# AdaLN attention and mixture-of-experts block: the gate's modulation apart from shift and scale, and three transposes and products moved in TensorE's order

## What was changed

The load of the early weights (shift, scale and gate of the attention, 192 KB) is split: shift and scale come first (128 KB), and the gate's 64 KB are issued behind the load of `late` (Wq, Wk, Wv and small weights), ahead of the second sequence. TensorE forms shift and scale first, then does the transposes of the first sequence's norm, and then the gate's product, into the other bank of `t_ps`. ScalarE moves the gate's columns out by an activation of their own, between the first sequence's `ht` and the first projection's eviction. In the units u = 2 and u = 4 the transposes of the next sequence's norm stand behind the unit's first scores, no longer ahead of them. The values of the last sequence move from the first to the second half step of u = 6, on TensorE and in VectorE's eviction.

```diff
-    VALUES_AT = {(1, 0): 0, (3, 0): 1, (HB * 2, HT - 1): 2, (U - 2, 0): 3}
+    VALUES_AT = {(1, 0): 0, (3, 0): 1, (HB * 2, HT - 1): 2, (U - 2, HT - 1): 3}
...
-            sp.dma_start(early_sb[:, B:B + 3 * D], early[:, B:B + 3 * D]).then_inc(early_in, 16)
+            sp.dma_start(early_sb[:, B:B + 2 * D], early[:, B:B + 2 * D]).then_inc(early_in, 16)
             sp.dma_start(late_sb[:], late).then_inc(late_in, 16)
+            sp.dma_start(early_sb[:, B + 2 * D:B + 3 * D], early[:, B + 2 * D:B + 3 * D]).then_inc(early_gate_in, 16)
             load_x(1)
...
-                act.activation(cols[:, SA:GA + 1], t_ps[0][:, 0:3 * B].rearrange("p (m b) -> p m b", m=3), ACT.Copy,
+                act.activation(cols[:, SA:CA + 1], t_ps[0][:, 0:2 * B].rearrange("p (m b) -> p m b", m=2), ACT.Copy,
                                scale=0.5).then_inc(cols_ready, 1)
...
             attention_columns()
             ht_make(0)
+            act.wait_ge(modulation_mm, 2)
+            act.activation(cols[:, GA], t_ps[1][:, 0:B], ACT.Copy, scale=0.5).then_inc(gate_cols_ready, 1)
             q_split_hi(0)
...
-            dve.wait_ge(cols_ready, 1)
+            dve.wait_ge(gate_cols_ready, 1)
             gate_columns(0, GA)
...
-                    dve.wait_ge(modulation_mm, 2)
+                    dve.wait_ge(modulation_mm, 3)
...
+                elif n == 1:
+                    pe.wait_ge(gate_cols_ready, 1)
                 for k in range(T):
                     i = pe.transpose(t_ps[n % 2][:, k * P:(k + 1) * P], p_sb[:, n % T, k * P:(k + 1) * P], ident[:])
...
-            modulation(t_ps[0], (SA, CA, GA))
+            modulation(t_ps[0], (SA, CA))
             n_transposes(0, 0, HT)
             pe.wait_ge(late_in, 16)
             pe.matmul(q_ps[:, 0:D], wq, wk, start=True, stop=True).then_inc(g_ready, 1)
             n_transposes(0, HT, T)
+            pe.wait_ge(early_gate_in, 16)
+            modulation(t_ps[1], (GA,))
             q_project(0)
             for u in range(U + 1):
                 b, first = u // HB, u % HB == 0
                 for i in range(HT):
+                    if u < U:
+                        scores(HT * u + i)
                     if i == 0 and first and 0 < b < B - 1:
                         n_transposes(b + 1)
-                    if u < U:
-                        scores(HT * u + i)
                     if u:
                         p_transposes(HT * (u - 1) + i)
```

## The program it belongs to

```python
mod = (silu(c) @ wmod).reshape(4, 6, 1, 128)
sa, ca, ga, sb, cb, gb = (mod[:, i] for i in range(6))   # shift, scale, gate, twice
ga = (2 * (ga >= 0) - 1) * maximum(abs(ga), 0.25)        # gb likewise
h = layernorm(x) * (1 + ca) + sa
x = x + ga * attention(h, Wq, Wk, Wv)                    # softmax(q k^T / sqrt(128)) v
h = layernorm(x) * (1 + cb) + sb
return x + gb * (shared_expert(h) + top2_experts(h))     # gelu, biases, router softmax
```

## Baseline

| what | us |
|---|---|
| median of three runs | 169.23 |
| time of the profiled execution | 167.82 |
| span of its profile | 165.9 |
| busy in the span: PE (TensorE) | 157.8 |
| busy: DVE (VectorE) | 142.4 |
| busy: ACT (ScalarE) | 132.9 |
| busy: POOL (GpSimd) | 48.0 |

### One profiled run, no edit

One profiled execution on the slowest core, in us unless ns is written; L12 is line 12 of the kernel. 1 busy time (PEld: TensorE's weight loads), 2 busy tenths in 40 slices (PEclk: granted clock), 3 DMA queues, 4 the chain that ended last, 5 costly groups with the idle time before them and its releaser, 6 DMA issues. The chain is left out here.

```text
span 165.9 us, 3011 instructions
## 1 busy us (share of the span) xinstructions
PE 157.8 (95%) x818; PEld 124.4 (75%) x818; DVE 142.4 (86%) x391; ACT 132.9 (80%) x251; POOL 48.0 (29%) x60
## 2 busy tenths in 40 slices
PE   7899999998999999899999999999999999999992
PEld 5556688986988876677778877788888888888860
DVE  2798957967898999989689999989999998989842
ACT  3437967898595996899898878899988889988842
POOL 6346066838995202109405800000000000000000
PEclk9999999999999999999999999999999999999999
DMA  5993000000001781049300010188011780010001
GB/s 134 299 424 119 4 0 0 2 4 0 0 0 39 205 276 53 0 143 304 124 0 2 0 63 0 42 267 252 9 65 38 232 296 5 0 65 0 0 4 63
DMA packets 8897, 14.66 MB, mean 88 GB/s; under 512 B 1208, under 2 KB 3664, under 8 KB 8624
## 3 DMA queue, kind: packets, MB, share of 16 engines
q1 hardware_dynamic: 8736, 14.46, 26.6%
q10 hardware_dynamic: 144, 0.00, 0.0%
HBM read 12.63 MB, written 1.84 MB: 87 GB/s over the span
## 5 line engine op out<-in xcount | busy, mean ns | idle before, releaser
L601 ACT ACTIVATE p_sb<-bank,late_sb 128x512 f32<-128x512 f32 x72 | 49.0, 681 | 4.8 <-PE bank L990 4.5
L939 DVE TENSOR_TENSOR t_lo<-pt_sb,t_hi 128x512 fp32r<-128x512 f32 x64 | 43.7, 684 | 2.5 <-ACT t_hi L613 2.4
L613 ACT ACTIVATE t_hi<-pt_sb 128x512 fp32r<-128x512 f32 x64 | 40.2, 628 | 6.2 <-DVE pt_sb L931 5.8
L988 PE MATMUL bank<-t_hi,w_hi 128*128 128x512 f32 x72 | 29.3, 407 | 1.5 <-DVE t_lo L939 1.2
L988 PE MATMUL bank<-h_hi,w_hi 128*128 128x512 f32 x72 | 28.7, 398 | 0.0
L990 PE MATMUL bank<-h_hi,w_lo 128*128 128x512 f32 x72 | 28.3, 393 | 0.0
L990 PE MATMUL bank<-t_hi,w_lo 128*128 128x512 f32 x72 | 28.2, 392 | 0.0
L989 PE MATMUL bank<-t_lo,w_hi 128*128 128x512 f32 x72 | 28.2, 392 | 0.0
L989 PE MATMUL bank<-h_lo,w_hi 128*128 128x512 f32 x72 | 28.1, 391 | 0.0
L931 DVE TENSOR_TENSOR pt_sb<-p_sb,w_sb 128x512 f32<-128x512 f32 x32 | 21.9, 685 | 1.1 <-ACT p_sb L601 0.5
L931 DVE TENSOR_TENSOR pt_sb<-p_sb,wb_even 128x512 f32<-128x512 f32 x32 | 21.9, 684 | 0.5 <-ACT p_sb L601 0.4
(11 more groups left out here) (134 smaller groups left out, 239.2 us busy)
## 6 DMA issues: line engine op xcount, KB each, us to landing
wb_even<-wt_dram SPq DMA_DIRECT2D x16, 256.0 KB, 5.4
w_sb<-wt_dram SPq DMA_DIRECT2D x16, 256.0 KB, 5.3
w_sb<-w SPq DMA_DIRECT2D x2, 1152.0 KB, 8.6
x_sb<-x SPq DMA_DIRECT2D x3, 256.0 KB, 4.9
wt_dram<-wst_t SPq DMA_DIRECT2D x12, 64.0 KB
out<-x_sb SPq DMA_DIRECT2D x3, 256.0 KB, 2.7
early_sb<-early SPq DMA_DIRECT2D x2, 192.0 KB, 3.7
x_sb<-x SPq DMA_DIRECT2D x2, 128.0 KB, 2.2
```

The costliest lines, as they stand in the source:

```text
L601: act.activation(act_sb[:, K % SL], hid_ps[K % AHEAD][:], ACT.Gelu, bias=b1[:, k // HC, k % HC:k % HC + 1]).then_inc(gelu_ready, 1)
L613: act.activation(t_hi[:, K % SL], src[:, K % SL], ACT.Copy).then_inc(t_hi_ready, 1)
L939: dve.tensor_tensor(t_lo[:, K % SL], src[:, K % SL], full(t_hi[:, K % SL]), ALU.subtract).then_inc(t_lo_ready, 1)
L988: pe.matmul(ps, lhs[0], rhs[0], start=start, stop=False)
```

## Expected

TensorE's expert products, almost without a gap from about 57 us, stay unchanged; only loads and attention before them move. Start 0, u = 2 0.4 and u = 6 0.3 sum to 0.7 us saved: 168.5 us, range 166.9 to 170.2.

## Measured

Change in run time: -0.58%.

The changed kernel takes 167.68 us (median of 20 runs, 166.5 to 168.78), the kernel before 169.3 us in the same comparison (167.26 to 171.0). The ratio is 0.9942, with a 95% interval of 0.9918 to 0.9965: about 1.0 us less. Medians are of all runs and ratios of the runs in the fast state alone, so a ratio need not be the quotient of the two medians beside it. In a later comparison on another chip it was 0.9953 (0.9926 to 0.9981).

The account below looks back on a forecast made before the run.

Parts of the forecast that it names:

- u = 2: Attention unit where TensorE sat 0.30 us for GpSimd's norm: scores first bring the context about 0.4 us sooner.
- u = 4: Attention unit where the transposes did not wait: scores first were expected to give nothing.
- u = 6: Attention unit where the last values waited 0.78 us: only VectorE's 0.28 us wait for the context surely saved, counted as 0.3.
- the risk named: Attention: `ht` of third and fourth sequence later, ScalarE hands 0.5 us on twice; with 0.3 us lost at start, 169.8 us.
- ScalarE's wait for the second row maximum: Last values' move: this 1.01 us wait shrinks by one eviction, about 0.7 us, and may pass some on.
- The start: Loads and first products: earlier weights against an added gate product and ScalarE instruction ahead of the first projection, counted 0.
- the second sequence would come as before: Start: VectorE's next work waits for the second sequence, behind which the same bytes lie as before; no gain counted.
- the 0.2 that the prediction had: Start: with 128 KB in place of 192, the early weights should land about 0.2 us sooner.
- two, as the prediction had it: Start: two products fewer ahead of the first transposes; with earlier weights, the first `ht` may come 0.2 us earlier.

## Afterwards

### Why the prediction was right

The prediction was 0.7 us saved, 168.5 us in a range of 166.9 to 170.2; measured were 167.68 us and, by the ratio 0.9942, about 1.0 us saved (0.6 to 1.4 by its interval).

**Main cause: TensorE's new order in two units of the attention (pairs of query tiles, numbered by u; here u = 2 and u = 6) saves 0.84 us between the profiles of before and after, and all of it reaches the end.** With the order alone changed, and the loads and the gate's product as before, the kernel took 0.9929 of the time before (0.9893 to 0.9964). The stretch from TensorE's first product of values to the residual that VectorE adds in u = 2 fell from 7.78 to 7.29 us, the one from the residual of u = 5 to that after the attention from 17.66 to 17.31; what follows took 109.6 us in both. From the first values to the end it was 150.7 to 150.8 us in all four profiles with both moves, and 151.6 in the two with neither.

**u = 2: said 0.4 us, measured 0.36 to 0.49.** Before, TensorE sat idle until GpSimd had finished the norm that it was to transpose; now scores, whose inputs are there, fill that time. So the context begins 5.22 us after the first values' product (20.95 - 15.73) and no longer 5.71 (19.99 - 14.28): the 0.30 us of idle time, and the overlap of products that follow without a stop (the scores begin at 17.92, 0.16 us before the transposes ahead of them end, at 17.48 + 0.60). VectorE waits about as long for the context as before (0.94 us after 1.02), only earlier: it has no work that could have set the end instead, so TensorE's gain comes through whole. How large it is depends on how late GpSimd is: in a third profile with the old order in u = 2 (that of the kernel with only the last values moved) the wait for the norm was 0.17 us and not 0.30, and the stretch 7.65 us and not 7.78. Against that one the new order's 7.29 saves 0.36, so the two moves together are worth 0.7 to 0.84 us by these profiles.

**u = 4: said nothing, and nothing it was.** The stretch from the residual of u = 2 to that of u = 5 is 16.55 us in both. But the risk named, that ScalarE's `ht` comes later and hands the delay on, was real: the `ht` made of the later transposes came 0.54 us later (7.03 us after the residual of u = 2, and 6.49 before). ScalarE had 0.73 us of waiting for a row maximum three instructions on, and 0.19 of it is left. The delay fell into that slack.

**u = 6: said 0.3 us of the 0.78 us that TensorE waited, measured 0.35.** The last values no longer wait for the router's product to be read from the PSUM bank that both use, and the context of that unit begins 1.02 us sooner (3.44 us after the residual of u = 5, and 4.46 before). The residual behind it begins only 0.35 us sooner, because VectorE is the limit there: it loses its 0.28 us wait for the context, the only one that it has in that unit, and instructions without a wait overlap a little more. The prediction had ScalarE's wait for the second row maximum perhaps pass some gain on: ScalarE gets it 0.59 us sooner and waits 0.62 us for it in place of 1.01, which adds nothing to the end. With this move alone the stretch was 17.31 us, the same as in the whole change.

**The start: said 0, and the profiles show no gain; one step of it was off.** That the second sequence would come as before, since the same bytes lie ahead of it, is not what the profiles show: its statistics began at 7.4, 7.6 and 8.4 us with the load split and at 6.5 to 7.3 in five profiles with one load. Part of this is one more load to issue: SyncE issues the loads in turn, about 0.47 us apart, and that of the second sequence went out at 3.07 to 3.08 us in the three and at 2.58 to 2.60 in the five. What the rest is stays open. With the start of the change alone the late sequence held the first row maximum back by up to 0.8 us (the scores ended at 8.95, it began at 9.72); in the two profiles of the whole change the scores were late themselves (10.35 and 10.55, it began at 10.47 and 10.60), and it cost 0.1 us at most. Against that the first weights came at 4.5 to 4.65 us, with 4.4 to 5.6 in the five with one load, so that the 0.19 us of the first pair of profiles, near the 0.2 that the prediction had, may be luck. One product fewer stands ahead of the first transposes, not two, as the prediction had it: the trace shows each product as two records.

What stays open is the mean worth of the start. Alone it took 0.9971 of the time before (0.9945 to 0.9997), which would be some tenths of a microsecond better; the whole change (0.9942 and 0.9953) is no faster than the order alone (0.9929), within intervals that overlap, and the whole change with the load in one piece gave 0.9942 against its 0.9953 on the same chip. No run here tells 0 from 0.4 us.

### What to carry to other kernels

A wait removed from the fullest engine is worth what the engine that sets the next stage can use: 0.30 us of idle TensorE gave 0.49 us where VectorE was waiting for it, and 0.78 us gave 0.35 where VectorE was busy; read the reader's own waits before counting the writer's. When two profiles differ in the wrong direction, compare stretches between the same instructions, not spans: here they agree within 0.02 us from execution to execution, but for one that was 0.13 us shorter by a shorter wait inside it, while the start before them moves by 1.5 us. Work that becomes late by a reordering is harmless if the next instruction of its engine waits longer for something else than the delay.

### What was not expected of the hardware

TensorE's speed at the start differs from execution to execution of nearly the same instructions, and the first row maximum goes with it. The first projection's products took 424 and 426 ns each in the profiles of before and of the start alone, where the row maximum began at 9.09 and 9.72 us; they took 559 to 669 ns in the other six, where it began at 10.31 to 11.11. The loads arrive at different times too, so this isn't the clock's share alone. In the kernel with the last values late alone, the windows (length; busy us of PE, PEld, DVE, ACT, POOL; granted clock; DMA share; GB/s) show its granted clock fall to half, that is 1.2 GHz, and come back to 2.4 GHz:

```profile
4.20:7.40 3.20, 2.49 (x15) 1.71 (x14) 2.81 (x15) 1.37 (x4) 1.41 (x2) 1.00 0.91 287
7.60:10.80 3.20, 3.20 (x5) 1.67 (x6) 1.37 (x9) 0.58 (x2) 2.05 (x2) 0.50 1.00 398
11.00:14.00 3.00, 3.00 (x21) 2.23 (x20) 2.93 (x16) 2.14 (x6) 0.00 (x0) 1.00 0.86 351
```

Before the fall TensorE was busy 2.49 of 3.20 us, before the rise all of the time, and VectorE waited 1.69 us for the first scores. The page of the Trainium skill "TensorE: Matmul & The Clock Gate", in "Part 1: The HAM clock gate", says that the clock is throttled by default, that activity releases it, and that the point varies from run to run; the traces agree as to the last two, with a rise after a stretch in which TensorE was busy throughout, and with a fall recorded between 7 and 8 us in three of eight profiles and none at the start of the other five. That the low level is the default no run here shows.

A granted clock of 1.00 in the first microseconds of a page can't be relied on. In the profile of the whole change every window from 0 to 12 us has 1.00, yet the projection's products, by line and shape, took 669 ns each:

```profile
L1026 PE MATMUL bank<-ht,g_f 128*128 128x256 f32 x4 | 2.1, 669 | 0.0
```

The same products in the profile of before, and in that of the kernel with only the scores of u = 2 and u = 4 put first, where the granted clock is recorded as 0.65 from 7 to 8 us and as 0.50 from 8 to 10:

```profile
L1021 PE MATMUL bank<-ht,g_f 128*128 128x256 f32 x4 | 1.3, 424 | 0.1
...
L1021 PE MATMUL bank<-ht,g_f 128*128 128x256 f32 x4 | 2.0, 667 | 0.4 <-ACT ht L484 0.4
```

So the 669 ns are those of the lower level, 1.2 GHz, though the windows say 1.00. The same page warns, in the same part ("Seeing it yourself"), that the events of the clock in a trace can be unreliable; durations of one instruction in two profiles are the better sign.
